# In attention, GpSimd begins Q's rotation of a unit only when VectorE's routing block or weight difference of that unit is done

**Trace summary.** The page is one execution under the profiler, slowest core; times in us unless marked ns, Lnnn a source line. Parts: engine busy times, 40 slices in busy tenths (PEclk is TensorE's granted clock), DMA queues, the critical chain, the costliest instruction groups (busy, mean ns, idle before and its releaser), DMA issues.

```text
span 470.3 us, 9075 instructions
## 1 busy us (share of the span) xinstructions
PE 411.4 (87%) x2545; PEld 362.9 (77%) x2545; DVE 306.8 (65%) x1041; ACT 269.3 (57%) x759; POOL 304.1 (65%) x247
## 2 busy tenths in 40 slices
PE   3798799999989887999999999999998999999600
PEld 3586688889977775887878888888887899999500
DVE  3557685557766888757678563587897666666326
ACT  2546657677766646675756872553587565656300
POOL 1475677658746646878668985367467777777713
PEclk9989989999999999999999999999999999999955
DMA  7591089999930001000000223355778788887684
GB/s 240 209 339 39 0 260 346 340 338 341 338 100 23 1 22 24 24 26 14 37 1 24 80 82 101 99 162 157 219 212 165 119 134 126 135 127 109 68 233 136
DMA packets 55449, 65.31 MB, mean 139 GB/s; under 512 B 3561, under 2 KB 48745, under 8 KB 55401
## 3 DMA queue, kind: packets, MB, share of 16 engines
q1 hardware_dynamic: 47096, 54.04, 37.7%
q0 software_dynamic: 8304, 10.69, 14.0%
HBM read 29.09 MB, written 35.62 MB: 138 GB/s over the span
## 4 chain that ended last, share of the span: by engine, by line
PE 51%; DVE 19%; ACT 12%; issue 8%; DMA 5%; POOL 3%; SPq 1%; ACTq 0%; DVEq 0%; POOLq 0%
PE bank L676 9%; PE bank L700 7%; PE bank L642 7%; PE bank L579 5%; PE bank L653 4%; PE bank L483 4%; ACT probs L965 3%; ACT work L945 3%; PE bank L522 2%; DMA sums<-out_of,ids 2%; PE bank L688 2%; ACT work L944 2%; PE bank L662 2%; DVE work L1220 2%; ACT probs L963 2%
## 5 line engine op out<-in xcount | busy, mean ns | idle before, releaser
L1721 POOL DMA_INDIRECT sums<-out_of,ids x47 | 77.8, 1655 | 27.9 <-ACT out_of L1107 20.4
L1686 POOL TENSOR_TENSOR probs<-probs,rsum 128x768 f32<-128x768 f32 x32 | 47.1, 1471 | 66.4 <-DVE rsum L1246 66.3
L579 PE MATMUL bank<-wo,oT 128*128 128x256 f32 x256 | 60.8, 380 | 0.0
L676 PE MATMUL bank<-w_all,xT 128*128 x282 | 56.8, 337 | 1.8 <-ACT w_all L927 0.7
L579 PEld LDWEIGHTS bank<-wo,oT 128*128 128x128 f32 x256 | 46.6, 190 | 5.5
L483 PE MATMUL bank<-hT,wq 128*128 128x256 f32 x360 | 49.9, 288 | 0.3 <-DVE work L1220 0.2
L676 PEld LDWEIGHTS bank<-w_all,xT 128*128 128x128 f32 x282 | 44.2, 188 | 4.2 <-issue 3.8
L483 PEld LDWEIGHTS bank<-hT,wq 128*128 128x128 f32 x360 | 45.1, 190 | 2.1 <-DVE work L1220 0.8
L1669 POOL TENSOR_TENSOR qT<-work 128x512 f32<-128x512 f32 x32 | 44.3, 1384 | 2.5
L700 PE MATMUL bank<-w_all,aT 88*128 x282 | 45.1, 296 | 0.0
L1664 POOL TENSOR_TENSOR work<-work,sinT 128x512 f32<-128x512 f32 x32 | 43.5, 1358 | 1.5 <-ACT work L945 1.5
(11 more groups left out here) (199 smaller groups left out, 978.1 us busy)
## 6 DMA issues: line engine op xcount, KB each, us to landing
x_rows<-blank SPq DMA_DIRECT2D x4, 4968.0 KB, 36.2
x_of_tile<-x_rows SPq DMA_DIRECT2D x47, 138.0 KB, 2.5
raw<-gate_up_dram SPq DMA_DIRECT2D x10, 512.0 KB
sums<-blank SPq DMA_DIRECT2D x3, 1152.0 KB, 8.1
summed<-sums SPq DMA_DIRECT2D x12, 256.0 KB, 5.3
raw<-down_dram SPq DMA_DIRECT2D x8, 352.0 KB
raw<-wq_dram SPq DMA_DIRECT2D x4, 512.0 KB
wo<-wo_dram SPq DMA_DIRECT2D x4, 512.0 KB, 8.4
```

The costliest lines, as they stand in the source:

```text
L579: mm = nc.tensor.matmul(y_ps[:, t, :], oT[:, j, t * P:(t + 1) * P], wo[:, 2 * p + j, :], start=(p == 0 and j == 0 and t == 0), stop=(p == ...
L676: mm = nc.tensor.matmul(gu_ps[t % 2], xT[:, t % 2, xsel, kc, :], w_gu[:, e, ws, kc, :, :].rearrange("p e g n -> p (e g) n"), start=(k == 0 ...
L1686: nc.gpsimd.tensor_tensor(e, e, by, ALU.mult).then_inc(norm_ok, 1)
L1721: nc.gpsimd.indirect_dma_start(sums_d[t % SUMS][:, :], bass.IndirectOffsetOnAxis(ids[:, t % IDS:t % IDS + 1], 0), out_of[:, t % 4, :], Non ...
```

**Starting point.**

| what | before |
|---|---|
| median of 3 runs | 472.06 us (470.22 to 475.82) |
| the profiled execution: its own time, its span | 472.1 us, 470.3 us |
| granted clock of TensorE, mean | 0.968 |
| busy: TensorE, its weight loads | 411.4 us (87%), 362.9 us (77%) |
| busy: VectorE, ScalarE, GpSimd | 306.8 us (65%), 269.3 us (57%), 304.1 us (65%) |
| chain that ended last | PE 51%, DVE 19%, ACT 12%, issue 8%, DMA 5%, POOL 3% |

**Task.**

```python
h = _layernorm(x) * (1 + ca) + sa
q, k = q * cos + rotate_half(q) * sin, k * cos + rotate_half(k) * sin
probs = softmax(q @ k.T * scale + causal)            # per head
x = x + ga * ((probs @ v) @ Wo)
h = _layernorm(x) * (1 + cb) + sb
topk_w, topk_ids = lax.top_k(softmax(h @ gate_w.T), 4)
for e in range(16):                                  # coef_e: the token's weight of expert e, or 0
    acc += coef_e * (silu(h @ w1_e.T) * (h @ w3_e.T)) @ w2_e.T
out = x + gb * (acc + sigmoid(h @ sgate_w.T) * shared(h))
```

**Modification.** GpSimd gets one more wait ahead of `q_rope` in every unit but those of the first sequence. In pair 0 (third sequence on) it waits for the places in the lists, in pair 5 for the best experts, in pair 6 for the coefficients, in pair 7 for the rank within a token; in units with a weight difference it also waits for that. K's rotation stays ahead of the wait. Two semaphores are new (`coef_ok`, `part_ok`); no arithmetic is changed.

```diff
+        def parts_until(i):
+            return sum(len(parts_of(j)) for j in range(FIRST_AT, i + 1))
+
+        def parts_by_unit(b, p, first_unit):
+            return min(max(UNITS * b + p - first_unit + 1, 0), parts_until(SHARED_AT - 1))
...
                 to = nc.vector.tensor_tensor(to[:, 1], of, to[:, 0].bitcast(F32), ALU.subtract)
-                if k == len(parts_of(i)) - 1:
-                    to.then_inc(dve_lo, 1)
+                to.then_inc(dve_lo if k == len(parts_of(i)) - 1 else part_ok, 1)
...
-                nc.vector.tensor_copy(row[:, b % 2, :, AT_TOKEN:ROW].bitcast(I32), token[...])
+                nc.vector.tensor_copy(row[:, b % 2, :, AT_TOKEN:ROW].bitcast(I32), token[...]).then_inc(coef_ok, 1)
...
+            def after_routing(b, p):
+                if p == 0 and b >= 2:
+                    pool.wait_ge(so_far_ok, b)
+                if p == 5:
+                    pool.wait_ge(r_step, ROUTING_STEPS * (b - 1) + 3)
+                if p == 6:
+                    pool.wait_ge(coef_ok, b)
+                if p == 7:
+                    pool.wait_ge(slot_step, SLOT_STEPS * (b - 1) + 2)
+                done = parts_by_unit(b, p, UNITS + 3)
+                whole = len([i for i in range(FIRST_AT, SHARED_AT) if parts_until(i) <= done])
+                if done > whole:
+                    pool.wait_ge(part_ok, done - whole)
+                if whole:
+                    pool.wait_ge(dve_lo, FIRST_AT + whole - len([i for i in BY_POOL if i < FIRST_AT]))
...
+                        if not first:
+                            after_routing(b, p)
                         q_rope(ab, ap)
```

More of the change, by code:

```diff
@@ L237, in build @@
         int_ok, num_ok, blank_ok, rows_zero, sums_zero = (sem(n) for n in ("int_ok", "num_ok", "blank_ok", "rows_zero", "sums_zero"))
+        coef_ok, part_ok = sem("coef_ok"), sem("part_ok")
         hb_ok, row_ok, chosen_ok, rank_ok, rank_out, slot_step, slot_ok, so_far_step, so_far_ok = (sem(n) for n in (
@@ L356, in build @@
         OF_NORM2 = slice(BATCH, BATCH + 1)
+        ROUTING_STEPS, SLOT_STEPS = 5, 5
         STEPS = 2 * SHARED_CHUNKS
@@ L1304, in router_max @@
                 nc.vector.tensor_reduce(rmax[:, :], lg[:, :, 0:EXPERTS], AX_X, ALU.max, negate=True).then_inc(rmax_ok, 1)
-            ROUTING_STEPS, SLOT_STEPS = 5, 5
             def counter(step, done):
@@ L1348, in routing @@
                                                ALU.is_lt, ALU.mult)
-                nc.vector.tensor_copy(row[:, b % 2, :, AT_TOKEN:ROW].bitcast(I32), token[:, b * NT:(b + 1) * NT].unsqueeze(2).to_broadcast([P, NT, ROW - AT_TOKEN]))
+                nc.vector.tensor_copy(row[:, b % 2, :, AT_TOKEN:ROW].bitcast(I32), token[:, b * NT:(b + 1) * NT].unsqueeze(2).to_broadcast([P, NT, ROW - AT_TOKEN])).then_inc(coef_ok, 1)
             def nth_of_token(b):
```

**Outcome.** The kernel now needs 2.6% less time.

| what | before | after |
|---|---|---|
| median, beside each other on one chip | 473.48 us (6 runs, 470.22 to 475.82) | 458.49 us (6 runs, 455.07 to 460.57) |
| ratio, with its 95% interval | | 0.9736 [0.9697, 0.9774] |
| profiled execution: its own time, its span | 472.1 us, 470.3 us | 458.9 us, 457.1 us |
| busy: TensorE, VectorE, ScalarE, GpSimd | 411.4, 306.8, 269.3, 304.1 us | 407.4, 293.3, 268.7, 302.8 us |
| chain that ended last: PE, DVE, ACT, POOL | 51%, 19%, 12%, 3% | 54%, 13%, 9%, 5% |

The kernel is 2.6% faster. VectorE did the same 1,041 instructions in 13.5 us less (306.8 - 293.3), while GpSimd's and ScalarE's busy times hardly moved.

A forecast was written before the change was run, and what follows sets the result against it. The prediction took the chain of waits in some ten units to run through VectorE's end-of-unit block; its terms summed to 12.8 us, of which 60%, about 7.6 us, was kept, giving 464.5 us, between 459.5 and 470.

The forecast's parts named there:

- the long VectorE instructions end with an instruction of GpSimd: VectorE's small SBUF instructions: the long ones lie beside a product or sum of Q's rotation and end with it.
- the rotation fits into GpSimd's waits: GpSimd's later rotation, two instructions of about 2.6 us, was to fit into its waits of up to 5.3 us.
- Q's sum is not missed: Q's sum from GpSimd's later rotation was said to be read only two units later.
- The sum of what VectorE's instructions had to give: Upper bounds for picks, rank, token copy, best experts and weight differences in the end-of-unit blocks, together 12.8 us.
- the picks: Routing picks on VectorE, 1.11 + 1.04 us to give in each of two units, 4.3 us.
- the ranks: Routing rank on VectorE, 0.97 us to give in each of two units, 1.9 us.
- The token copy: Token copy on VectorE, about 1.6 us to give in two units, one of them only half as long.
- the weight differences: Weight differences on VectorE, of which three were said to have about 1 us to give, 3 us.
- The best experts' 2 us: Best experts on VectorE, about 1 us to give in each of two units.
- only 60% of it would be kept: Share of the 12.8 us kept, about 7.6 us, for remaining collisions and TensorE's small idle time.
- The collisions with K's rotation: K's rotation on GpSimd was said to still collide after the change, one reason for keeping 60%.
- The 3.3 us of TensorE's idle time in two units: TensorE's idle in the two widest units, 17.73 us busy of 21.0, a reason for keeping 60%.

**Why the prediction was right in its direction and its mechanism, and too small.**

The main cause of the measured outcome: VectorE's block at the end of a unit was held up by GpSimd's rotation of Q, because the block's long instructions, those with two inputs in SBUF and the copies, casts and operations with a scalar, did not run beside the rotation, and the block is on the chain that paces those units. Over attention's second half and a little more (from the reciprocals of the 13th pair to those of the last) the kernel became 13.58 us shorter. Moved behind the block, the rotation holds up nothing that counts. A kernel without the new waits, in which GpSimd's rotation was cut to a sliver in those units, took 461.99 us where the kernel before took 471.25 us (ratio 0.9726, the change 0.9736); the change with a GpSimd product and sum of the same size put back at the old place took 474.86 us (1.0054), and the first three of the units that had gained then had the lengths of before to 0.01 us. Part of that time is the extra work of GpSimd, so the proof lies in these three units and in the cut rotation, not in the whole of the 474.86 us.

- **That the long VectorE instructions end with an instruction of GpSimd: right.** In the first pair of the third sequence the two picks of the routing went from 1.38 and 1.27 to 0.29 us each, the weight difference ahead of them from 1.75 to 0.68. The Trainium skill, page "SBUF — State Buffer", section "Who interferes with whom", says that a VectorE instruction with two SBUF inputs contends with a GpSimd instruction that reads SBUF, not with one that only writes it, and that the first to issue has its way. The traces agree: beside GpSimd memsets put at the old place the rank, a routing step, kept 0.19 us and a weight difference 0.29 us. On who has its way they agree in most places (a GpSimd product 0.08 us ahead of a weight difference held it), but not where a VectorE remainder was recorded 0.48 us ahead of a GpSimd scaling and still ended after it.
- **That the rotation fits into GpSimd's waits and that Q's sum is not missed: right.** GpSimd waited 38.6 us for the reciprocals before and 17.0 us after. The worst that the later rotation did was small: in that same unit GpSimd started to scale the next probabilities at 171.28, 0.57 us after the reciprocals had ended, because the residual sum ran until then; the two units that grew, the second and the last of the third sequence, grew by 0.18 and 0.16 us.
- **The sum of what VectorE's instructions had to give, called an upper bound, 12.8 us: right in kind, too small in size.** The instructions that it names became 14.6 us shorter: in routing the picks 4.2, the ranks 1.9, the token copies 2.2 and the best experts 2.2, and besides the weight differences 4.1. Two terms were short. The token copy was put at 1.6 us with one of the two long ones at half length, which misreads the row: both took 1.27 us, and its median of 0.80 lies between one of them and a later one of 0.33. Of the weight differences four and not three had about 1 us to give. The best experts' 2 us stand in none of the rows that the prediction names; they measured 2.2. A cast that it does not name gave another 0.67. Of these 15.3 us the stretch kept 13.58: seven units became shorter by just what their instructions lost. The second of the two ranks gave nothing: its unit, the last of the third sequence, took 9.56 us with a rank of 1.16 us and takes 9.72 with one of 0.19, since the chain there now runs through TensorE's matmuls back to back for 8.56 us.
- **That only 60% of it would be kept, because K's rotation and the scaling of probabilities still collide and TensorE has little idle time: wrong, and this is the step that failed.** It priced 7.6 us; the ratio of 0.9736 on 473.5 us is 12.5. The collisions with K's rotation were there before and after alike (VectorE's scan beside it took 0.80 us before, 0.79 and 0.81 after), so they took nothing from the gain. The 3.3 us of TensorE's idle time in two units were taken for a limit. The same two stretches became 4.80 us shorter (10.88 + 10.08 against 9.23 + 6.93), and TensorE's busy time in them fell from 17.7 to 16.2 us. Recorded busy time is no floor; the traces suggest two reasons, neither of them tested by a run. The marks are VectorE's, so matmuls move across them: 111 were recorded between the marks before and 106 after. And a matmul's record is longer than the pace at which matmuls follow each other: eight of the output projection pass in 1.73 us on the chain, 0.22 us each, while their records average 0.38 us, so that a schedule with gaps would count more busy time for the same work. Over the whole stretch TensorE had 12.9 us of idle time (152.35 - 139.48), of which 3.8 are left (138.77 - 134.98), and its busy time fell by 4.5 us. The two units did not stand for the rest either: the gain came from eight. That TensorE would stop the gain was right at the end of it: it is now busy in 97% of the stretch (134.98 of 138.77 us), so by this record little is left there for a freer VectorE to gain; no run shows it.
- **The measured time** of 458.49 us lies under the low end of the range, 459.5; by the ratio, on the time before that the prediction started from, it would be 459.6 (472.06 x 0.9736).

One stretch ahead of the first of the new waits that bind became 1.15 us longer (the third unit of the second sequence, 6.84 to 7.99 us). It looks like the same mechanism: there VectorE's split remainder and GpSimd's sum begin together, and which one is first is decided by hundredths of a microsecond. Timeline before:

```profile
121.17 0.69 DVE L1191 TENSOR_TENSOR hT<-hbuf,hT 128x512 fp32r<-128x512 f32 x1 [0.70 <-ACT hT L904]
121.17 1.85 POOL L1669 TENSOR_TENSOR qT<-work 128x512 f32<-128x512 f32 x1
```

and after:

```profile
119.81 1.29 POOL L1675 TENSOR_TENSOR qT<-work 128x512 f32<-128x512 f32 x1
119.83 1.82 DVE L1200 TENSOR_TENSOR hT<-hbuf,hT 128x512 fp32r<-128x512 f32 x1 [0.70 <-ACT hT L913]
```

Where VectorE was first it took 0.69 us and GpSimd 1.85; where GpSimd was 0.02 us ahead, GpSimd took 1.29 and VectorE 1.82. The six traces fall into these two lengths, 6.84 or 6.85 (two) and 7.98 or 7.99 (four); each group has a kernel with the new waits and one without them, so it is no cost of the change. Whether an ordering wait there would settle it was not tried.

**What to carry to other kernels.**

Where a small VectorE instruction between SBUF tiles takes 0.2 us in one place and 1.3 in another, look at what GpSimd does beside it. If VectorE's is the one on the chain, a semaphore that starts the GpSimd work behind it can cost next to nothing where GpSimd waits later in the unit anyway: here such waits in eleven units were worth 2.6%, and two units grew by 0.18 and 0.16 us. Price it by adding up, instruction by instruction, what the long ones have over their shortest. Take the slack of another engine as a limit only from the whole stretch in question, and don't take its recorded busy time for the least that it needs.

**What the runs showed of the hardware that was not expected.**

- A small instruction can lose as much as a large one: the token copy of 128x8 elements went from 0.16 to 1.27 us, as far as the GpSimd instruction beside it reached.
- An instruction can wait for several others: with GpSimd's instructions back to back, VectorE's 128x512 remainder (0.69 us alone) took 3.74 us and ended after the second of two, although it is recorded as starting 0.48 us ahead of the first.
- What an instruction reads and writes decides who is held: beside GpSimd memsets the rank and a weight difference, with two inputs in SBUF, kept their 0.19 and 0.29 us, and an operation with a scalar on 128x2 waited for the memset's end (0.53 us). The Trainium skill's page "SBUF — State Buffer", section "Who interferes with whom", says the first, and has copies, casts and `tensor_scalar` among the instructions that can contend with GpSimd.
- One-input instructions of other kinds were seen not to be held: a reciprocal of 128x2 took 0.17 us in the midst of a GpSimd product and of a GpSimd memset alike, and a reduction of 128x128 (0.28 us, at 239.12) ran within GpSimd's residual sum (238.89 to 240.24).
- The remainders of the probabilities, with one of their two inputs in PSUM, were not held: they took 1.01 us for two beside the rotation and away from it.
